# Memory projections: inner products of keys on TensorE, substitution on VectorE alone

### Which function is being tuned?

```python
q = proj(Wq); k = proj(Wk); v = proj(Wv)        # 4096 tokens, 16 heads of 16
k = k / jnp.maximum(jnp.linalg.norm(k, axis=-1, keepdims=True), 1e-12)
alpha = jax.nn.sigmoid(alpha_raw) * 0.5
def t_step(M, kv):
    k_t, v_t = kv
    Mk = jnp.einsum('bhde,bhe->bhd', M, k_t)
    forget = Mk[..., :, None] * k_t[..., None, :]
    write = v_t[..., :, None] * k_t[..., None, :]
    return (M - alpha * forget + beta * write, None)
```

### What does the change do?

The keys of both groups get buffers of their own, and the loop over the two groups is written out. TensorE forms the inner products: GpSimd multiplies the turned keys by a mask that keeps the heads of one parity and carries the factor, and for each tile of 128 tokens TensorE multiplies 32 rows (two heads) at a time, 16 products in four banks. Of a bank only the pairs within a piece are read: VectorE and ScalarE copy from the banks into one of three buffers, and 8 transfers of 16 x 1 KB per tile lay them as rows of A, issued by SyncE and ScalarE. q and v are projected after the dots of both groups. VectorE alone substitutes, in place in k, in two halves of 8 heads. The key work of a quad is done in two parts of two tokens rather than four of one. The diff's added lines, cut to their core (the removed ones stand in the functions above):

```diff
+    G, QUADS, TILES = N // GROUP, GROUP // CH, GROUP // P
+    PAIR = 2 * HD16
+    HALVES = 2
+    BUFFERS = 3
+    PIECES = P // SUB
...
+        k = two("k", [P, SUB, D])
...
+        masked = two("masked", [P, HH, 2, P])
+        dots = st.sb("dots", [P, BUFFERS, PIECES, H16, SUB])
+        v = dots[:, 0:2].rearrange("p b s h j -> p (b s h j)").rearrange("p (x n) -> p x n", n=D)
+        A = two("A", [P, SUB, H16, SUB])
+        own = two("own", [P, HP * HD16 * (SUB - 1)])
...
+        for g in range(G):
+            for c in range(QUADS):
+                jobs += [("k", g, c)] + [("kT", g, c - 1, m) for m in range(HH)] * (c > 0)
+            jobs += [("kT", g, QUADS - 1, m) for m in range(HH)]
+            jobs += [("dots", g, t) for t in range(TILES)]
+        for g in range(G):
+            for c in range(QUADS):
+                jobs += [("v", g, c)] + [("q", g, c, m) for m in range(KD)]
...
+        ACT_BANKS = {0: (0,), 1: (0, 1, 2, 3)}
+        ACT_PIECES = {0: range(4, PIECES), 1: range(6, PIECES)}
+        STEPS = range(SUB - 1, 0, -1)
...
+            for s in pieces:
+                n = t * PIECES + s
+                eng.dma_start(A[g][n:n + 1, :, :, :], dots[s * SUB:(s + 1) * SUB, buffer(g, t), s]).then_inc(s_laid[buffer(g, t)], 16)
...
+            for g in range(G):
+                act_s.wait(sp, ("kT", g, QUADS - 1, HH - 1))
+                sp.dma_start(rows(scr["kT"])[:, :, g * GROUP:(g + 1) * GROUP], laid[:]).then_inc(s_kT, 16)
+                for t in range(TILES):
+                    act_s.wait(sp, ("dots", g, t, ACT_BANKS[g][-1]))
+                    if g == 0:
+                        dve_s.wait(sp, ("dots", g, t, 3))
+                    lay(sp, g, t, [s for s in range(PIECES) if s not in ACT_PIECES[g]])
...
+                for t in range(TILES):
+                    if t >= 2:
+                        mm.wait(pool, ("dots", g, t - 2))
+                    here = laid[:, :, t * P:(t + 1) * P].unsqueeze(2).broadcast_to([P, HH, 2, P])
+                    pool_s.done(nc.gpsimd.tensor_tensor(masked[t % 2][:], here, share_of[:].unsqueeze(3).broadcast_to([P, HH, 2, P]), ALU.mult),
+                                ("masked", g, t))
...
+                if kind == "dots":
+                    pool_s.wait(pe, ("masked", g, c))
+                    for half in range(HH):
+                        for odd in range(2):
+                            for p in range(4):
+                                r = slice(p * PAIR, (p + 1) * PAIR)
+                                last = nc.tensor.matmul(at[p][:, (2 * half + odd) * P:(2 * half + odd + 1) * P], masked[c % 2][r, half, odd, :],
+                                                        laid[r, half, c * P:(c + 1) * P], start=True, stop=True)
+                mm.done(last, job)
...
+                for t in range(TILES + 1):
+                    if t < TILES:
+                        mm.wait(act, ("dots", g, t))
+                        if emptied(g, t):
+                            act.wait_ge(s_laid[buffer(g, t)], emptied(g, t))
+                        for p in ACT_BANKS[g]:
+                            from_ = bank[banks_of(("dots", g, t))[p]]
+                            for half in range(HH):
+                                last = copy(by_piece_and_head(g, t, p, half), products(from_, half))
+                            act_s.done(last, ("dots", g, t, p))
+                    if t > 0:
+                        act_s.wait(act, ("dots", g, t - 1, ACT_BANKS[g][-1]))
+                        if g == 0:
+                            dve_s.wait(act, ("dots", g, t - 1, 3))
+                        lay(act, g, t - 1, ACT_PIECES[g])
...
+            measure_and_make(0)
+            for t in range(TILES):
+                mm.wait(dve, ("dots", 0, t))
+                if emptied(0, t):
+                    dve.wait_ge(s_laid[buffer(0, t)], emptied(0, t))
+                for p in range(4):
+                    if p not in ACT_BANKS[0]:
+                        from_ = bank[banks_of(("dots", 0, t))[p]]
+                        for half in range(HH):
+                            last = V.tensor_copy(by_piece_and_head(0, t, p, half), products(from_, half))
+                        dve_s.done(last, ("dots", 0, t, p))
+            measure_and_make(1)
+            for g in range(G):
+                for j in range(BUFFERS):
+                    dve.wait_ge(s_laid[j], 16 * PIECES * len(range(j, (g + 1) * TILES, BUFFERS)))
+                if g == 0:
+                    act_s.wait(dve, ("kT", 0, QUADS - 1, HH - 1))
+                for i in STEPS:
+                    heads = lambda part: slice(part * HP * HD16, (part + 1) * HP * HD16)
+                    laid_out = lambda part: own[part][:, 0:i * HP * HD16].rearrange("p (r h e) -> p r h e", r=i, h=HP)
+                    for part in range(HALVES):
+                            dve_s.wait(dve, ("rows", g, i + 1, part))
+                        elif g > 0:
+                            dve_s.wait(dve, ("rows", g - 1, 1, part))
+                        dve_s.done(tt(laid_out(part), A[g][:, i, part * HP:(part + 1) * HP, 0:i].rearrange("p h r -> p r h").unsqueeze(3).broadcast_to([P, i, HP, HD16]),
+                                      k[g][:, i:i + 1, heads(part)].rearrange("p r (h e) -> p r h e", e=HD16).broadcast_to([P, i, HP, HD16]), ALU.mult),
+                                   ("share", g, i, part))
+                    for part in range(HALVES):
+                        dve_s.wait(dve, ("share", g, i, part))
+                        dve_s.done(tt(k[g][:, 0:i, heads(part)], k[g][:, 0:i, heads(part)], own[part][:, 0:i * HP * HD16].rearrange("p (r n) -> p r n", r=i), ALU.add),
+                                   ("rows", g, i, part))
```

More of the change, by code:

```diff
@@ L1652, in every_16th, with __init__, done, wait @@
     return a.rearrange("p (s x) -> p x s", x=SUB)
-def memory_projections(nc, io, scr):
+class Order:
+    def __init__(self, sem, names, passed):
+        self.sem, self.passed, self.at = sem, passed, 0
+        self.value = {x: n + 1 for n, x in enumerate(names)}
+        assert len(self.value) == len(names)
+    def done(self, ins, name):
+        self.at += 1
+        assert self.value[name] == self.at, (name, self.at)
+        return ins.then_inc(self.sem, 1)
+    def wait(self, eng, name, alone=False):
+        eng.wait_ge(self.sem, self.value[name])
+        if alone:
+            apart(eng, self.passed)
@@ L1663, in memory_projections @@
+def memory_projections(nc, io, scr):
+    G, QUADS, TILES = N // GROUP, GROUP // CH, GROUP // P
[3 more added lines that the diff above has]
+    PIECES = P // SUB
     with ExitStack() as ctx:
         st = Stage(nc, ctx, "mproj", scr)
[L1665 removed]
+        wk, wq, wv = (st.sb(x, [P, KD, D]) for x in ("wk", "wq", "wv"))
         ident = st.sb("ident", [P, P])
[L1667 to L1668 removed]
@@ L1669, in memory_projections @@
[L1669 to L1676, removed]
@@ L1677, in memory_projections @@
-        laid = st.sb("laid", [P, HH, GROUP])
+        blocks, parity = st.sb("blocks", [P, HP]), st.sb("parity", [P, 2])
+        raw, share_of = st.sb("raw", [P, HH]), st.sb("share_of", [P, HH, 2])
+        two = lambda n, s: [st.sb(f"{n}{j}", s) for j in range(2)]
+        xT = two("xT", [P, KD, GROUP])
+        k = two("k", [P, SUB, D])
+        q = two("q", [P, KD, CH])
+        square = two("square", [P, 2, D])
+        length2, length, bounded, inv = (two(n, [P, TT * H16]) for n in ("length2", "length", "bounded", "inv"))
@@ L1684, in memory_projections @@
[L1684 to L1694, removed]
@@ L1695, in memory_projections @@
-        near = [(hp, i) for hp in range(HH) for i in range(1, SUB) if i not in FAR]
-        near += [None] * (len(far) - len(near))
-        dve_names = []
[L1698 to L1710, removed]
@@ new lines, in memory_projections, with banks_of, emptied_by @@
+        for g in range(G):
+            for c in range(QUADS):
+                jobs += [("v", g, c)] + [("q", g, c, m) for m in range(KD)]
+        def banks_of(job):
+            kind, g, n = job[0:3]
+            if kind in ("k", "v"):
+                return [2 * (n % 2) + u for u in range(2)]
+            if kind == "dots":
+                return [4 * ((n + 1) % 2) + p for p in range(4)]
+            return [4 + 2 * (n % 2) + job[3]]
+        def emptied_by(job, n):
+            kind, g = job[0:2]
+            if kind == "k":
+                return dve_s, (*job, n)
+            if kind == "dots":
+                return (act_s if n in ACT_BANKS[g] else dve_s), (*job, n)
+            return act_s, ((*job, n) if kind == "v" else job)
@@ new lines, in last_users @@
+        def last_users(at):
+            users = []
+            for b in banks_of(jobs[at]):
+                for m in range(at - 1, -1, -1):
+                    if b in banks_of(jobs[m]):
+                        users.append((jobs[m], banks_of(jobs[m]).index(b)))
+                        break
+            return users
```

(204 more changed lines are left out.)

87 lines of the change are left out of this document (removed).

### Where does the old version spend its time?

The page is one execution under the profiler, slowest core; times in us unless marked ns, Lnnn a source line. Parts: engine busy times, 40 slices in busy tenths (PEclk is TensorE's granted clock), DMA queues, the critical chain, the costliest instruction groups (busy, mean ns, idle before and its releaser), DMA issues. The chain is left out here.

```text
span 4537.7 us, 53885 instructions
## 1 busy us (share of the span) xinstructions
PE 3656.6 (81%) x17474; PEld 1672.2 (37%) x17563; DVE 2486.8 (55%) x3976; ACT 1439.2 (32%) x2018; POOL 1668.4 (37%) x1362
## 2 busy tenths in 40 slices
PE   8889999979997899977596504057797998999994
PEld 3322222223332433325354302023355554555553
DVE  5589999945552155533523497955695572111113
ACT  2247777743332233332132302011253221111111
POOL 0032222226665056662263073723552221222221
PEclk9979999989998999988698756578898998999997
DMA  5542323211102511113224402023354013333333
GB/s 174 186 74 60 73 62 69 56 58 35 38 26 73 193 37 38 40 41 116 91 85 137 168 17 93 0 84 92 114 155 151 28 38 109 105 97 92 103 82 83
DMA packets 323883, 382.97 MB, mean 84 GB/s; under 512 B 52016, under 2 KB 252992, under 8 KB 322688
## 3 DMA queue, kind: packets, MB, share of 16 engines
q1 hardware_dynamic: 270912, 285.83, 20.4%
q0 software_dynamic: 35776, 73.97, 6.4%
q10 hardware_dynamic: 17024, 20.97, 1.3%
HBM read 240.69 MB, written 135.76 MB: 83 GB/s over the span
## 5 line engine op out<-in xcount | busy, mean ns | idle before, releaser
L571 DVE TENSOR_REDUCE modulated_mx<-modulated_ring 128x1 f32<-128x512 f32 x1024 | 651.5, 683 | 52.2 <-PE modulated_ring L478 46.0
L555 ACT ACTIVATE modulated_probs<-modulated_scores 128x1024 f32<-128x1024 f32 x512 | 496.1, 1021 | 182.0 <-PE modulated_scores L499 181.9
L2861 DVE TENSOR_TENSOR expert_h<-expert_gelu,expert_bank 128x512 f32<-128x512 f32 x128 | 88.0, 688 | 391.6 <-PE expert_bank L2829 391.6
L2789 POOL DMA_INDIRECT scratch_acc<-expert_y,expert_idx x64 | 101.0, 1579 | 485.0 <-DVE expert_y L2866 442.9
L508 PE MATMUL modulated_acc<-modulated_probs,modulated_v 128*32 128x512 f32 x2048 | 273.5, 606 | 0.6 <-ACT modulated_probs L555 0.6
L478 PE MATMUL modulated_ring<-modulated_k,modulated_q 64*128 64x512 bf16 x1024 | 239.5, 399 | 34.1 <-DMA modulated_v<-scratch_v 23.0
L499 PE MATMUL modulated_scores<-modulated_q,modulated_k 128*128 128x512 bf16 x945 | 255.7, 383 | 10.9 <-issue 5.1
L910 POOL TENSOR_TENSOR causal_total<-causal_total,causal_probs 128x1024 f32<-128x1024 f32 x96 | 225.6, 2350 | 86.5 <-ACT causal_probs L831 85.5
L910 POOL TENSOR_TENSOR meta_total<-meta_total,meta_probs 128x1024 f32<-128x1024 f32 x96 | 225.6, 2350 | 86.5 <-ACT meta_probs L831 85.5
L2829 PE MATMUL expert_bank<-expert_xT,expert_wg 128*128 128x512 f32 x512 | 243.2, 598 | 7.8 <-ACT expert_xT L2841 7.8
L853 DVE TENSOR_REDUCE causal_mx<-causal_maxima 128x2 f32<-128x1024 f32 x120 | 146.0, 1217 | 183.8 <-PE causal_maxima L737 183.8
(11 more groups left out here) (471 smaller groups left out, 6970.1 us busy)
## 6 DMA issues: line engine op xcount, KB each, us to landing
expert_wg<-x_WgT SPq DMA_DIRECT2D x16, 1024.0 KB, 4.9
expert_wu<-x_WuT SPq DMA_DIRECT2D x16, 1024.0 KB, 6.9
expert_wd<-x_WdT SPq DMA_DIRECT2D x16, 1024.0 KB, 5.4
modulated_k<-scratch_k_part SPq DMA_DIRECT2D x192, 64.0 KB, 3.0
modulated_q<-scratch_q_part SPq DMA_DIRECT2D x192, 64.0 KB, 3.1
scratch_v<-proj_v SPq DMA_DIRECT2D x8, 1024.0 KB, 6.7
modulated_v<-scratch_v SPq DMA_DIRECT2D x16, 512.0 KB, 4.6
scratch_M<-steps_snap SPq DMA_DIRECT2D x16, 512.0 KB, 3.3
```

The lines of the kernel that those rows point to most:

```text
L555: nc.scalar.activation(probs[u % NPROBS][i][:], sc[i][:], ACT.Exp, scale=SCALE).then_inc(s_exp, 1)
L571: V.tensor_reduce(mx[h % 2][:, x // 2, 1 - j % 2, j // 2, x % 2:x % 2 + 1], ring[bank_of["max", 4 * m + j]][:], AX.X, ALU.max).then_inc(s_ ...
L2789: added[j].done(G.indirect_dma_start(out=scr["acc"], out_offset=bass.IndirectOffsetOnAxis(ap=idx[j][a][:], axis=0), in_=y[j][:, a, :], in_ ...
```

### What were the times without the change?

| what | us |
|---|---|
| median of 3 runs | 4529.64 |
| profiled execution | 4539.38 (span 4537.7) |
| PE busy over the span | 3656.6 |
| VectorE (DVE) busy | 2486.8 |
| ScalarE (ACT) busy | 1439.2 |
| GpSimd (POOL) busy | 1668.4 |
| from VectorE's last work of the stage before to this stage's end | 2532 to 2969 of the span |

### What happened to the run time?

Faster: a run takes 2.9% less time than it did.

The kernel took 4404.84 us (median of 4 runs, 4401.7 to 4405.63) against 4531.48 us of the kernel before in the same session. The ratio is 0.9711, with a 95% interval of 0.9693 to 0.9728: by the ratio it is faster by 131 us of 4531, between 123 and 139; the medians differ by 127 us.

What follows compares the result with a forecast made beforehand. The memory projections' stage was taken as stretches in series, each bounded by the engine ending last: 22 + 61 + 22 + 78 + 71 = 254 us against 406. With 4 us for seams, 148 us off 4530 gave 4382 us, range 4350 to 4425.

Steps and rivals of the forecast that it cites:

- Keys: Key stretch of each group: with a third of the columns plus the transposes left, an estimated 22 us per group.
- Dots of the first group: First group's inner products on PE, emptied by VectorE: 3.8 us per tile of 128 tokens, 61 us for 16 tiles.
- Dots of the second group: Second group's inner products, with ScalarE's eight halves and two issues: 3.8 us per tile, 60 us, under the first substitution.
- Substitution: Both groups' substitutions by VectorE alone: 78 us for the first with masking beside it, 71 us for the second.
- the masks on GpSimd: Masking on GpSimd during the first substitution: may add 7 us to it.
- The rival: Laying of dots: 16-partition transfers into one partition served serially, 2 us each; dots 128 and 192 us, near 4555; slower 0.04.
- seams: Allowance in the memory projections' stage beyond the summed stretches: 4 us.

### Why was the prediction right or wrong?

The prediction was 4382 us, in a range of 4350 to 4425, with 0.93 for faster. Measured were 4404.84 us: the direction and the range held, and the saving was 127 us by the medians, 131 by the ratio, and not 148. The total is partly luck: the keys took 32.4 us more than forecast, and cheaper dots and a shorter start and end, which were misses too, gave back 23 of them.

**The main cause.** Before the change VectorE made the inner products of the keys, 74 us for each of two groups, with TensorE idle. On TensorE, with transfers that lay the products into rows, the first group's take 47 us, and the second group's run under the first substitution, where VectorE is busy for 81.7 us anyway. Two stretches of 74 us have become one of 47: that is 101 of the 141.5 us by which the stage is shorter in the profiles. The rest is 20 us in the key stretches, out of which the products for q and v have moved, 12 in the substitutions and 9 at the stage's start and end. When the first substitution was made to wait for both groups' products, the kernel took 4468.85 us: VectorE idled 77 us, the substitution fell from 81.7 to 68.1 us, and 64 us in all were lost. So the overlap alone is about half of the gain of 127 to 131 us. That the first group's fall from 74 to 47 us is due to TensorE is read from the trace; it was not tried by itself.

**Keys, forecast 22 us per group: this term failed.** It was 41.3 and 35.1 us. I added up TensorE's products and turns and took the rest as hidden. But the change makes a quad's keys in two steps: VectorE and ScalarE take the next quad's squares and lengths first, and those wait for the next quad's products, while TensorE can go on only after the turns of the keys. Each quad is a chain, and TensorE sat idle three times in the first group, for 4.0 to 4.9 us. With the keys made in one step, and nothing else changed, the stretches took 27.8 and 24.5 us and the kernel 4379.85 us, 25 us less. So the two-step order is what kept the steps from overlapping. Of the 5.8 and 2.5 us that remain over the forecast, the trace of the first group shows TensorE idle for 1.3 us ahead of the first turns and for 3.5 ahead of the last; no run tried them.

**Dots of the first group, forecast 61 us: too high by 14.** I had 16 small products at 0.28 us, 4.5 us per tile and less if they overlapped, and took 3.8 us per tile; it was 2.95. The timeline shows the 16 products of a tile in 1.2 us where the granted clock was 1.00 and in 2.1 where it was 0.50, with neighbours in the order on different 32-row strips of the operands. The Trainium skill, in "TensorE: Matmul & The Clock Gate", Part 3 on packing small matmuls, says that products whose operands lie in different 32-row strips run concurrently. The trace agrees, with 0.07 us per product at the granted clock 1.00, where a turn of full height took 0.13 (eight in 1.04), and 0.13 at 0.50, where a turn took 0.28; no run tried the same products on one strip. What sets a tile is VectorE's six copies (2.08 us in all) and the transfers that free a buffer. I had the issue of a transfer at 0.36 us; it took 0.59. With all eight issued by SyncE a tile took 5.04 us in place of about 2.95, and the kernel 4448.54 us, so sharing the issues between two engines is worth 41 to 44 us.

**Dots of the second group, forecast 60 us, hidden.** They took 79 us, from 2673 until the last transfer landed at 2752, and were hidden, since the substitution above them took 81.7 us. The margin was 2.6 us, not 18. I had 3.8 us per tile, ScalarE's copies and two issues; in the trace a tile took 4.0 to 4.9 in the middle of the stretch, as ScalarE waited 1.6 to 2.6 us ahead of each for a buffer whose transfers had not landed. SyncE had six issues per tile, 3.5 us at 0.59.

**Substitution, forecast 78 and 71 us: 81.7 and 68.3.** The sums held by two misses that offset each other in part: VectorE alone, forecast 71 us, took 68.3, and the masks on GpSimd, forecast 7 us, cost 13.4. That VectorE alone is faster than VectorE with GpSimd's help was read from the profile before, where instructions took 1.20 ns per element without GpSimd beside them and 1.44 with it. With four of 16 heads of the second group given back to GpSimd, that substitution took 81.8 us in place of 68.3, and the kernel 4417.63 us. The first is slow for the same reason: GpSimd's masks run beside it, and a pair of VectorE's instructions of one size drops from 3.46 to 2.62 us when the masks end. Each of the 16 masks costs VectorE 0.84 us: 16 of the 60 instructions are longer by that much, and the other 44 take what they take in the second substitution. The Trainium skill, in "SBUF — State Buffer", "Who interferes with whom", says that an instruction of VectorE with two inputs in SBUF contends with a GpSimd instruction that reads SBUF. The trace agrees: beside a mask VectorE's instructions were longer, and the masks took 1.04 us alone and, 15 of 16, 1.75 to 2.95 us beside the substitution.

**The rival, transfers into one partition served one after the other, near 4555 us.** Its own terms give 435 us of stage against 406, so 4559. It did not happen: a transfer landed 2.2 us after its issue, but with eight on one queue the issues followed each other every 0.63 us, and the landings overlapped.

The sum: keys 32.4 us worse than forecast, dots 13.8 better, substitutions 1 worse. On the other side, 9.1 us at the stage's start and its last store were not forecast, and the 4 us left for seams were not needed, so the stage gained 141.5 us. In the profiles 6.3 of them were given back elsewhere in the kernel.

### What carries over to other kernels?

When one engine's work moves to another, ask first what it can run under: here the second group's 79 us of inner products cost 13.6 us, since another engine was busy for that long anyway. Before you delay a step by one turn to overlap it, follow the order on every engine: here the delayed step came to wait for the next turn's input, and the plain order was 25 us faster. Help from GpSimd beside VectorE is worth its price only if VectorE does not slow down by more than it is spared: a quarter of the heads taken off it made the stretch 13.5 us longer.

### What did the runs show of the hardware?

A wait of 4 us on TensorE cost more than 4 us. A wait of the changed kernel for the keys and the turns and products after it, in three parts, with the granted clock behind the five engines' busy times:

```profile
2571.20:2575.20 4.00, 0.01 (x1) 0.01 (x1) 3.22 (x6) 3.01 (x5) 0.00 (x0) 1.00 0.00 0
2575.20:2575.70 0.50, 0.50 (x5) 0.50 (x6) 0.00 (x0) 0.00 (x0) 0.00 (x0) 1.00 0.00 0
2575.70:2579.10 3.40, 3.40 (x13) 2.86 (x12) 0.00 (x0) 0.00 (x0) 0.00 (x0) 0.50 0.00 0
2579.10:2581.50 2.40, 2.38 (x11) 2.08 (x9) 0.00 (x0) 0.00 (x0) 0.00 (x0) 1.00 0.00 0
```

And two quads of the kernel with the keys in one step, where TensorE does not stop:

```profile
2561.50:2566.20 4.70, 4.70 (x26) 4.62 (x27) 3.14 (x6) 2.05 (x3) 0.00 (x0) 1.00 0.00 0
2566.20:2570.70 4.50, 4.50 (x24) 4.25 (x23) 3.32 (x6) 3.13 (x5) 0.00 (x0) 1.00 0.00 0
```

The granted clock was full (2.4 GHz) during the wait and in the first 0.5 us of the work behind it, then half (1.2 GHz) for 3.4 us of that work, and then full again. The eight products of a quad took 4.97 us there, and 3.8 us where the clock was full throughout. So this gap was paid again in the work behind it, and a stretch that shows a low clock may have a wait as its cause.

In the first substitution VectorE lost 0.84 us to each of GpSimd's 16 masks, which took 1.04 us each when VectorE did not substitute.
